# An inverse transform stage: longer runs of one intermediate tensor, and column transforms issued four channels at a time

**Profile.** The page is one execution under the profiler, slowest core; times in us unless marked ns, Lnnn a source line. Parts: engine busy times, 40 slices in busy tenths (PEclk is TensorE's granted clock), DMA queues, the critical chain, the costliest instruction groups (busy, mean ns, idle before and its releaser), DMA issues. The chain is left out here.

```text
span 7623.4 us, 110163 instructions
## 1 busy us (share of the span) xinstructions
PE 6686.0 (88%) x36704; PEld 4281.4 (56%) x36704; DVE 5414.4 (71%) x10761; ACT 4040.8 (53%) x6054; POOL 326.3 (4%) x274
## 2 busy tenths in 40 slices
PE   4999999999999899499999889999999999537997
PEld 2555555555555555377777646665666666423443
DVE  8999999999999997556676755555555554366665
ACT  4888988888988899322222233434434343101121
POOL 0000000000000000010000000000000000000010
PEclk9999999999999999799999999999999999668998
DMA  2122222222222211566666586767666675599999
GB/s 83 74 74 75 74 75 74 75 74 75 74 75 74 75 74 50 159 211 193 206 214 204 195 216 160 178 160 181 168 174 169 170 179 141 181 325 270 327 316 300
DMA packets 793696, 1176.91 MB, mean 154 GB/s; under 512 B 201842, under 2 KB 683618, under 8 KB 780226
## 3 DMA queue, kind: packets, MB, share of 16 engines
q1 hardware_dynamic: 640450, 916.81, 40.0%
q10 hardware_dynamic: 133120, 140.54, 7.1%
q0 software_dynamic: 19712, 114.31, 3.8%
HBM read 706.59 MB, written 464.91 MB: 154 GB/s over the span
## 5 line engine op out<-in xcount | busy, mean ns | idle before, releaser
L454 PE MATMUL a_PS<-a_H,a_band 128*128 128x448 f32 x5120 | 2117.0, 569 | 272.8 <-DVE a_H L556 189.4
L454 PEld LDWEIGHTS a_PS<-a_H,a_band 128*128 128x128 f32 x5120 | 990.5, 200 | 1242.2 <-issue 1020.2
L1279 PE MATMUL d_PS<-d_N,d_Bd 128*128 128x504 f32 x3072 | 1375.8, 600 | 79.8 <-ACT d_R L1386 56.4
L369 ACT ACTIVATE a_L<-a_PS,a_eps 128x896 f32<-128x896 f32 x1024 | 1024.1, 1000 | 296.6 <-PE a_PS L454 295.9
L1279 PEld LDWEIGHTS d_PS<-d_N,d_Bd 128*128 128x128 f32 x3072 | 577.3, 194 | 734.8 <-issue 730.8
L1462 DVE TENSOR_TENSOR d_X<-d_R,d_X 128x504 f32<-128x504 f32 x512 | 347.8, 679 | 877.2 <-ACT d_R L1386 876.2
L378 ACT ACTIVATE a_X<-a_L,a_alp 128x224 f32<-128x224 f32 x1024 | 820.1, 801 | 15.3 <-DVE a_L L565 15.3
L1386 ACT ACTIVATE d_R<-d_PS,d_b 128x504 f32<-128x504 f32 x512 | 346.7, 680 | 780.4 <-PE d_PS L1279 677.3
L1137 DVE SCALAR_TENSOR_TENSOR c_XO<-c_PS,c_XC 128x128 f32<-128x128 f32 x1792 | 470.7, 406 | 314.7 <-PE c_PS L1009 314.7
L563 DVE TENSOR_TENSOR a_L<-a_L 128x1792 f32<-128x1792 f32 x256 | 517.2, 2020 | 180.0 <-ACT a_L L369 180.0
L1590 DVE TENSOR_TENSOR e_OUT<-e_PS,e_X 112x224 f32<-112x224 f32 x1024 | 428.7, 537 | 276.3 <-PE e_PS L1544 156.0
(11 more groups left out here) (185 smaller groups left out, 8137.8 us busy)
## 6 DMA issues: line engine op xcount, KB each, us to landing
d_X<-tmp_x SPq DMA_DIRECT2D x512, 252.0 KB, 5.0
a_X<-in_x SPq DMA_DIRECT2D x32, 3584.0 KB, 11.6
c_XC<-tmp_x SPq DMA_DIRECT2D x224, 512.0 KB, 4.8
tmp_x<-d_X SPq DMA_DIRECT2D x512, 204.8 KB
tmp_x<-a_X SPq DMA_DIRECT2D x32, 3136.0 KB, 11.6
tmp_x<-c_XO SPq DMA_DIRECT2D x128, 784.0 KB, 7.0
d_XR<-tmp_x ACTq DMA_DIRECT2D x256, 392.0 KB, 5.5
e_X<-tmp_x SPq DMA_DIRECT2D x128, 784.0 KB, 18.1
```

Source lines behind the costliest of these rows:

```text
L369: act.activation(out, PS[:, b0:b0 + 2, 0:2 * W], ACT.Ln, bias=eps[:, 0:1]).then_inc(sem["ln_done"], 1)
L454: last = pe.matmul(PS[:, 2 * (j % 2) + k, 0:2 * W], band[:, pos, :], Hb[:, u % 2, level, y1:y1 + HALF, :].rearrange("p y c -> p (y c)"), s ...
L1279: last = pe.matmul(PS[:, c % 2, 0:NW], Bd[:, c * 3 + s, :], N2[:, c % 4, :, s:s + NY], start=(s == 0), stop=(s == 2))
```

**Timings so far.**

| what | value |
|---|---|
| profiled execution, its own time | 7624.95 us |
| its span | 7623.4 us |
| TensorE (PE) busy over the span | 6686.0 us, 88% |
| VectorE (DVE) / ScalarE (ACT) busy | 5414.4 us / 4040.8 us |
| inverse stage: first x3 load issued, last output add started | 6908.6 us, 7600.0 us |
| in it, VectorE waiting for x3 transfers (`e_X`) | 120.3 us, 25 times |
| in it, VectorE waiting for row transforms | 156.0 us, 191 times |
| in it, TensorE's row transforms waiting for VectorE | 51.7 us, 35 times |
| in it, output transfers issued at | 7253.29 us for one sample, 7298.39 us for the next |
| x3 load of the inverse stage, issue to landing | 18.1 us (median), 784.0 KB each, 128 of them |
| convolution stage: x3 reload, issue to landing | 5.5 us (median), 392.0 KB each, 256 of them |

**Computes.**

```python
def _L3_conv_ref(x, R_real, R_imag):
    R = R_real + 1j * R_imag
    kX, kY = R.shape[-2:]                                  # 64, 64
    nX = x.shape[1]
    xt = jnp.moveaxis(x, -1, -3)
    xd = jsp_fft.dct(xt, type=2, axis=-1, norm='ortho')
    xf = jnp.fft.rfft(xd, axis=-2, norm='ortho')
    nXf, nY = xf.shape[-2:]
    y = jnp.einsum('ijab,ejab->eiab', R, xf[..., :kX, :kY])
    yp = jnp.pad(y, ((0, 0), (0, 0), (0, nXf - kX), (0, nY - kY)))
    yr = jnp.fft.irfft(yp, n=nX, axis=-2, norm='ortho')
    yd = jsp_fft.idct(yr, type=2, axis=-1, norm='ortho')
    return jnp.moveaxis(yd, -3, -1)

x = x + _L0_conv_ref(_gn(x), ...)            # fractal
x = x + _L1_conv_ref(_gn(x), ...)            # spectral, 32 x 32 modes
x = x + _L2_conv_ref(_gn(x), ...)            # 7 x 7 depthwise, ReLU
x = x + _L3_conv_ref(_gn(x), ...)            # spectral, 64 x 64 modes
```

**Patch.** x3 in DRAM becomes sample, row, channel group (8), column phase (4), channel in the group (4), column: for one row, a channel group's four phases now lie together. The convolution stage's store keeps runs of 4 x 56 floats; its reload has runs of 4 x 4 x 56 floats, and the inverse stage's load runs of 2 x 4 x 4 x 56. The tile X3 takes the same order. The column transform is issued for two pairs of channels in a row, then the row transform for two pairs; the wait ahead of it is for both pairs of PSUM banks, and its semaphore rises by two at the end.

```diff
@@ pass_conv, store
-    sp.dma_start(d["x3"][e, :, ph, cg * CG:cg * CG + CG, :].rearrange("(b r) c y -> r b (c y)", r=RB),
+    sp.dma_start(d["x3"][e, :, cg, ph].rearrange("(b r) c y -> r b (c y)", r=RB),
                  X3[rows, cg % 2].rearrange("r b c y -> r b (c y)")).then_inc(x3out[cg % 2], 16)
@@ pass_conv, reload
-    act.dma_start(XR[:, cg % 2, t].rearrange("p k c y -> p k (c y)"),
-                  d["x3"][e, t * R:t * R + R, :, cg * CG:cg * CG + CG, :]
-                  .rearrange("p k c y -> p k (c y)")).then_inc(x3in[cg % 2], 16)
+    act.dma_start(XR[:, cg % 2, t], d["x3"][e, t * R:t * R + R, cg]).then_inc(x3in[cg % 2], 16)
@@ pass_inverse
-        X3 = z.sb("X3", [R, NLG, T, NP, LG, NY])
+        X3 = z.sb("X3", [R, NLG, T, LG // CG, NP, CG, NY])
...
-    sp.dma_start(X3[:, lg, t], d["x3"][e, t * R:t * R + R, :, lg * LG:lg * LG + LG, :])\
+    sp.dma_start(X3[:, lg, t], d["x3"][e, t * R:t * R + R, lg * (LG // CG):(lg + 1) * (LG // CG)])\
       .then_inc(xin[lg], 16)
...
 def over_columns(e16, par, cp):
-    after(pe, sem["vev_done"], e16 + (cp - 1))
-    for k in range(2):
-        half = slice(64 * k, 64 * k + 64)
-        last = pe.matmul(PS[:, 2 * (cp % 2) + k, 0:W],
-                         UT[half, par].rearrange("b a h (q c) -> b (a h q) c", c=C // 2)[:, :, cp],
-                         Di[half, :], start=True, stop=True)
-    last.then_inc(sem["vps_ready"], 1)
+    after(pe, sem["vev_done"], e16 + cp)
+    for two in range(2):
+        for k in range(2):
+            half = slice(64 * k, 64 * k + 64)
+            last = pe.matmul(PS[:, 2 * two + k, 0:W],
+                             UT[half, par].rearrange("b a h (q c) -> b (a h q) c", c=C // 2)[:, :, cp + two],
+                             Di[half, :], start=True, stop=True)
+    last.then_inc(sem["vps_ready"], 2)
...
     over_columns(e16, par, 0)
-    over_columns(e16, par, 1)
-    for cp in range(16):
+    for cp in range(0, 16, 2):
         if cp + 2 < 16:
             over_columns(e16, par, cp + 2)
         over_rows(e16, cp)
+        over_rows(e16, cp + 1)
@@ pass_inverse, VectorE
-    X3[:, lg, t, :, 2 * k + c, :], ALU.add)
+    X3[:, lg, t, k // 2, :, 2 * (k % 2) + c, :], ALU.add)
@@ program
-    ("x3", (B, ROWS3, NP, C, NY))
+    ("x3", (B, ROWS3, NCG, NP, CG, NY))
```

More of the change, by code:

```diff
@@ L1738 @@
         d[name] = nc.dram_tensor("in_" + name, a.shape, mybir.dt.from_np(a.dtype), kind="ExternalInput").ap()
-    for name, shape in (("x1", (B, H, W, C)), ("x2", (B, ROWS2, NP, C, NY)), ("x3", (B, ROWS3, NP, C, NY)),
+    for name, shape in (("x1", (B, H, W, C)), ("x2", (B, ROWS2, NP, C, NY)), ("x3", (B, ROWS3, NCG, NP, CG, NY)),
                         ("spec1", (B, 16, P, 32)), ("y1", (B, 2, 512, 64)), ("spec3", (B, P, 2048)), ("y3", (B, 2, 2048, 64))):
```

**Forecast.** The prediction took transfers to bound the inverse stage. Of 61 us less x3 packet time it counted 40 to 45 us, with nothing for TensorE's order or the convolution stage: 7,572 us, range 7,540 to 7,602.

**Outcome.** The edit saved 0.89% of the run time.

The changed kernel takes 7550.05 us (median of four runs, 7537.22 to 7559.6), the kernel before in the same comparison 7616.42 us. The ratio is 0.9911, 95% interval 0.9892 to 0.9929: 66 us faster. The profiled execution took 7550.94 us, its span is 7549.4 us.

A forecast was written before the change was run, and what follows sets the result against it.

The forecast's parts named there:

- the 43 us: Inverse stage: 61 us less engine time for x3's load over sixteen engines, of which 40 to 45 us were counted.
- Transfers bound the stage: Inverse stage: transfers, not TensorE, set the pace; a sample takes about 44.7 us, TensorE's work 38.5 us of it.
- The 44.7 us that the prediction gave a sample: Inverse stage: time per sample before the change, against TensorE's 38.5 us; the rest mostly waits for x3.
- Fewer packets cost less engine time: Inverse stage, x3 load: 14,336 packets instead of 57,344 cost 3,960 instead of 4,930 us of engine time.
- TensorE's order only leaves it waiting longer: Inverse stage: two channel pairs in 4.36 instead of 4.82 us, 58 us over the stage, only lengthening waits for x3.
- The statement that the order lets the shorter transfers show fully: Inverse stage: TensorE's 58 us saving makes sure that the shorter x3 transfers show fully in the time.
- The reload in the convolution stage is off the path: Convolution stage: the reload's longer runs do not change the time, because its transfers have idle time.
- TensorE coming back at half rate after longer waits: Inverse stage, slower case, chance 0.04: no engine time spared, two more half-rate returns a sample, 1.5 us each; near 7,655 us.

**Why the prediction was right on the time and wrong on the mechanism.**

The forecast was 7,572 us, some 43 us faster; the change measured 66 us faster, a ratio of 0.9911 (0.9892 to 0.9929). That the time fell into the range was luck: the 43 us were counted for a saving that hardly exists, and 16 of the 66 us came from a stage that was put at nothing.

**The main cause.** Longer x3 runs made the kernel faster because the queues share the DMA engines packet by packet, not byte by byte. Output and x3 together move at 414 GB/s, x3 alone at 272. Before the change a packet of x3 had 1792 bytes and one of the output 7168, so x3 got 99 GB/s beside 316 and 68% of it was moved afterwards, alone, at the low rate. With 7168 bytes on both sides it got an equal share where both were under way, and 28% was left for the low rate. Per sample and per direction 6.42 MB move: before, 6.42 MB / 316 GB/s = 20.3 us with the output, 4.4 MB / 272 = 16.2 us of x3 alone and some 6.5 us of modes, 43 us; after, 6.42 / 239 = 26.9 us with the output, 1.7 / 278 = 6.1 us alone and the modes' 6 to 7 us, 39 to 40 us. From one sample's output to the next the profiles have 43.1 and 38.8 us. The run that settles it changed only the output's transfers, in the changed kernel, from runs of 7168 bytes to runs of 28,672 in a quarter as many transfers: x3 fell back to 93 GB/s beside 315, and the kernel took 7623.42 us, as slow as before (ratio 1.0014). The same on the kernel before made it 60 us slower (1.0077).

The Trainium skill has this rule: in "DMA: Bandwidth & Descriptors", section "Queues, rings and completion order", it says that each engine goes round the queues that have work "at *packet* granularity". The traces agree: 99 to 316 GB/s at packet lengths of one to four, 93 to 315 at one to four with both four times as long, 203 to 212 at one to one, 44 to 367 at one to sixteen. x3's somewhat larger share than strict turns would give comes mostly from the microseconds in which one of the two starts or ends; without those it is 91 to 329, 83 to 336, 210 to 211 and 26 to 400, where turns give 83 to 331, the same, 207 to 207 and 24 to 390.

**Transfers bound the stage: right.** Leaving out the loads of fourteen samples' modes and the waits for them, and nothing else, took the kernel before to 7562.21 us (0.9920), as much as the change gave. VectorE's waits for x3, without the one at the stage's start, fell from 97 to 38 us with the change. The 44.7 us that the prediction gave a sample contain the stage's start and end; between them it was 43.1.

**Fewer packets cost less engine time: the step that failed.** It drew a line through 245 ns for an output packet and 55 ns for one of 896 bytes and read 86 ns for 1792 bytes and 276 ns for 7168, 61 us in all over sixteen engines, of which 40 to 45 were counted. The upper point was poor: the 16,384 packets of the output's queue include 2,048 of 4 bytes, and its data packets have 7168 bytes and took 279 ns. The failure lies elsewhere, though: no line over the length gives a packet's time, because that hung on what was under way beside it. From 7000 to 7400 us, away from the moments in which a transfer of the other queue starts or ends, an x3 packet of 1792 bytes took 74 ns beside an output and 111 ns with x3 alone; one of 7168 bytes took 274 and 421. All x3 packets together did fall from 366 to 300 us over sixteen engines, near the 61 us forecast, but mostly because more of them ran beside an output. Fewer packets by themselves are worth little: where x3 is alone, 1792 and 7168 bytes give 272 and 278 GB/s, some 8 us if all of x3 were moved so, and in the kernel with 28,672-byte output runs x3's packets were as few as in the change and nothing was gained. So the saving that was forecast hardly exists; another one of similar size stood in its place. The profile before had the hint: at DMA shares near 100% the rate swung between 178, 242 and 421 GB/s, so the share of busy time was no measure of what the engines could move.

**TensorE's order only leaves it waiting longer: right.** The order alone gave 7620.71 us, ratio 0.9993 (0.9983 to 1.0002), and the new x3 layout with the old order 0.9913, as much as the whole change. Two pairs of channels do take 4.35 instead of 4.82 us, and that is real time once transfers make room: without the mode loads the changed kernel went to 7514.07 us (0.9871), where the kernel before without them, with TensorE busy for 393.62 of 400 us, stood at 0.9920. The statement that the order lets the shorter transfers show fully is not borne out by the times; in one pair of profiles the stage took 649.5 us with it and 662.5 without.

On why fewer changes of phase help, the Trainium skill, "TensorEngine Tiling (Array Packing)", section "Key Properties", says that a change of tiling mode drains TensorE. The trace is in line with it, 0.47 us saved per change and back left out. In the profile's rows the column transforms have 64 rows and the row transforms 128; that these count as two tiling modes is not shown, and no run here separates a drain from other causes.

**The reload in the convolution stage is off the path: wrong, by 16 us.** Its transfers are, but their issuing is not. ScalarE issues the 256 reloads in its own stream, and the rows of the two kernels (min/median/max ns, first and last start) show what an issue took with 448 runs and with 112:

```profile
L1337 ACTq DMA_DIRECT2D d_XR<-tmp_x x256: 569/596/1556, 4495.2 to 6515.2; - x128
```

```profile
L1337 ACTq DMA_DIRECT2D d_XR<-tmp_x x256: 318/324/1037, 4503.6 to 6506.2; - x128
```

That is 256 x 0.27 = 70 us less of ScalarE's stream, in a stage where TensorE waits for ScalarE. These waits account for 10 of the 16 us (busy us, mean ns | idle before and its main releaser; before, then after):

```profile
L1279 PE MATMUL d_PS<-d_N,d_Bd 128*128 128x504 f32 x3072 | 1375.8, 600 | 79.8 <-ACT d_R L1386 56.4
```

```profile
L1279 PE MATMUL d_PS<-d_N,d_Bd 128*128 128x504 f32 x3072 | 1370.5, 598 | 69.2 <-ACT d_R L1384 46.2
```

From the first to the last load issued in that stage it is 2000.7 us before and 1984.8 after; six profiles with the old layout lie between 1998.4 and 2005.0, four with the new one between 1981.1 and 1984.9. The loads also land a little sooner (5.0 us after 5.5), but ScalarE waited for one only once, for some 10 us, in either kernel. That the issue time is the cause is argued from these rows; no run took it by itself.

**TensorE coming back at half rate after longer waits: did not come.** The prediction's slower case was that longer runs spare no engine time and that two more returns a sample at half rate, 1.5 us each, end near 7,655 us (over sixteen samples they come to 48 us, so 7,663). The condition nearly came true, yet the time fell. The granted clock of 7000 to 7400 us is 0.96 before and 0.97 after. It fell to 0.94 with the order alone, where TensorE did wait longer, and the time did not suffer.

**What to carry to other kernels.**

When two queues keep the DMA engines full, compare the lengths of their packets before the cost of a packet: the queue with the shorter ones gets the smaller share, and what it has left is moved alone. Give the transfer that the next step waits for runs at least as long as its neighbour's; making the neighbour's runs longer can slow the kernel, as it did here by 60 us. It paid in time here because x3 alone moved at 272 GB/s and beside the output the engines moved 414; where both rates are alike, a larger share only changes which transfer lands first (argued from these numbers, not run). Look at the GB/s of short stretches, not at the busy share, and ask what is under way in each.

**What the runs showed of the hardware that was not expected.**

- Loads alone and loads beside stores go at different rates with the engines full in both: x3 alone at 272 to 278 GB/s with runs of 1792 or of 7168 bytes, x3 and output together at 407 to 416. It is the loads alone that are slow, not the mix that is fast: the output nearly alone moved 407 GB/s.
- The modes' load in runs of 128 bytes moved some 170 GB/s alone (178 in the row of 7195 to 7202.5 us, at a DMA share of 1.10), and 9 beside the output's 407.
- Beside another queue's packets a packet took the same time again and again, 74 ns for 1792 bytes, 272 for 7168 and 1062 for 28,672 (medians). With x3 alone its packets took half as long again, 111 and 421 ns on average.
- The time to issue one load fell with the number of its runs: from a median of 596 to 324 ns on ScalarE's queue, 448 runs against 112.
- A packet of the software queue can hold several runs: with output runs of 1792 bytes the records show packets of 5376.
